# Scratch layouts with 8 KB rows, and the causal mask of the scores moved from TensorE to GpSimd

**Trace summary.** How to read it: one execution, slowest core, us unless ns; L and a number is a source line. 1 busy time by engine, 2 the same in 40 slices (tenths; PEclk the granted TensorE clock), 3 DMA queues, 4 the chain that set the end, 5 groups by cost and what they waited for, 6 DMA issues and landing times.

```text
span 2121.3 us, 25086 instructions
## 1 busy us (share of the span) xinstructions
PE 1901.5 (90%) x9562; PEld 1321.9 (62%) x9562; DVE 1314.1 (62%) x1659; ACT 890.2 (42%) x1191; POOL 345.3 (16%) x300
## 2 busy tenths in 40 slices
PE   4789887899899983699899999999999999989997
PEld 0335445555555552377677777677777777667786
DVE  4566767566566649769468459567459567578110
ACT  4646654477676761361362530262530261432000
POOL 0013433324323500000000001100001100011011
PEclk8889998699999996799999999999999999999999
DMA  7547456999999915357467659577559668669675
GB/s 262 162 110 215 130 150 172 305 293 295 296 287 297 304 40 208 144 194 280 156 255 294 223 174 259 168 288 283 218 171 267 190 252 292 253 163 256 155 184 120
DMA packets 137853, 464.71 MB, mean 219 GB/s; under 512 B 32128, under 2 KB 32768, under 8 KB 120320
## 3 DMA queue, kind: packets, MB, share of 16 engines
q1 hardware_dynamic: 105136, 324.16, 48.3%
q0 software_dynamic: 30432, 128.46, 19.6%
q10 hardware_dynamic: 2160, 10.43, 1.4%
HBM read 323.79 MB, written 139.20 MB: 218 GB/s over the span
## 4 chain that ended last, share of the span: by engine, by line
PE 43%; DVE 10%; ACT 4%; DMA 2%; issue 2%; SPq 0%; POOLq 0%; POOL 0%; DVEq 0%; ACTq 0%
PE ps L1964 15%; PE ps L1770 8%; PE ps L1772 7%; PE ps L1771 7%; DMA up<-up_s_scratch 2%; DVE Y L2290 2%; PE ps L1829 1%; PE ps L1838 1%; ACT L1993 1%; PE ps L1867 1%; DVE hidden L2233 1%; DVE hidden L2239 1%; PE ps L1879 1%; DVE hidden L2236 1%; PE ps L1790 1%
## 5 line engine op out<-in xcount | busy, mean ns | idle before, releaser
L1964 PE MATMUL ps<-XH,sign_half 128*128 128x512 f32 x768 | 305.6, 398 | 4.4 <-DVE product_scaled L2388 4.4
L1964 PE MATMUL ps<-XL,sign_half 128*128 128x512 f32 x768 | 301.0, 392 | 0.0
L1770 PE MATMUL ps<-ZH,up 128*128 128x512 f32 x512 | 204.4, 399 | 14.1 <-DVE ZL L2319 8.9
L1197 ACT ACTIVATE probs<-ps 128x512 f32<-128x512 f32 (+3 forms) x384 | 176.3, 490 | 95.7 <-PE ps L1112 73.9
L1771 PE MATMUL ps<-ZL,up 128*128 128x512 f32 x512 | 200.3, 391 | 0.0
L1772 PE MATMUL ps<-ZH,up 128*128 128x512 f32 x512 | 200.2, 391 | 0.0
L1964 PEld LDWEIGHTS ps<-XH,sign_half 128*128 128x128 f32 x768 | 145.3, 189 | 45.5 <-issue 9.4
L1964 PEld LDWEIGHTS ps<-XL,sign_half 128*128 128x128 f32 x768 | 145.3, 189 | 31.9 <-issue 1.9
L1296 DVE CUSTOM_DVE_ANT_0 masked_scores<-ps,wide_mask 128x128 f32<-128x128 f32 (+3 forms) x256 | 120.7, 486 | 67.2 <-PE ps L1086 66.2
L1127 PE MATMUL ps<-probs,values 128*32 128x512 f32 (+3 forms) x768 | 137.7, 500 | 0.0
L1127 PE MATMUL ps<-probs,ones_sum 128*32 128x512 f32 (+3 forms) x768 | 137.7, 500 | 0.0
(11 more groups left out here) (366 smaller groups left out, 4048.1 us busy)
## 6 DMA issues: line engine op xcount, KB each, us to landing
sign_half<-sign_s_scratch SPq DMA_DIRECT2D x128, 512.0 KB, 5.0
up<-up_s_scratch SPq DMA_DIRECT2D x58, 1024.0 KB, 6.4
proj<-proj_s_scratch SPq DMA_DIRECT2D x58, 640.0 KB, 4.0
X<-in_x_read POOLq DMA_DIRECT2D x16, 1024.0 KB, 9.2
xn_scratch<-X SPq DMA_DIRECT2D x16, 1024.0 KB, 14.8
sign_raw<-in_sign SPq DMA_DIRECT2D x32, 512.0 KB, 5.7
sign_s_scratch<-sign_raw SPq DMA_DIRECT2D x32, 512.0 KB, 6.9
up_s_scratch<-weight_split SPq DMA_DIRECT2D x16, 1024.0 KB, 10.3
```

The source lines that it names most:

```text
L1197: eng.activation(PT[p % NPT][:, e, 0:w], ps[:, score_bank(v, p, e), 0:w], ACT.Exp, scale=HD ** -0.5).then_inc(ex.sem, ex.unit)
L1770: eng.matmul(out_ap, lh, rh, start=start, stop=False, skip_group_check=True)
L1964: mm = eng.matmul(ps[:, sign_bank(m)], s, x[:, n], start=n + w == 0, stop=n == NF - 1 and w == len(operands) - 1, skip_group_check=True)
```

**Timings so far.**

| what | value |
|---|---|
| median of 3 runs | 2123.54 us (2118.36 to 2124.84) |
| the profiled execution | 2123.09 us, span 2121.3 us |
| mean granted clock of TensorE | 0.951 of full speed |
| TensorE busy | 1901.5 us (90%) |
| VectorE, ScalarE, GpSimd busy | 1314.1, 890.2, 345.3 us (62%, 42%, 16%) |
| DMA | 464.71 MB, mean 219 GB/s |

**Reference program.**

```python
def attention(qkv_in, qkv_w, pos):                      # b=2, l=1024, 16 heads of 32, float32
    q, k, v = jnp.split(qkv_in, 3, axis=-1)
    ...
    q = rope(q, pos); k = rope(k, pos)
    scores = jnp.einsum('bqhd,bkhd->bhqk', q, k) / np.sqrt(HD).astype(np.float32)
    mask = jnp.tril(jnp.ones((l, l), dtype=bool))
    scores = jnp.where(mask, scores, jnp.float32(-1e+30))
    p = jax.nn.softmax(scores, axis=-1)
    o = jnp.einsum('bhqk,bkhd->bqhd', p, v)
    return o.reshape(b, l, H)
```

**Modification.**

- q and k scratch is laid out so that a row of a pair (two heads by 1024 tokens) is 8 KB in one piece, and a pair's operands come in 4 transfers in place of 12; two of them read their source twice, by a broadcast. The scratch of the normalized x is laid out by block and partition, also with 8 KB rows, written in four pieces as each is scaled; x's layout and the weights that meet it are reordered on the host to fit.
- The mask products are gone. GpSimd sets the probabilities above the diagonal to zero after the exponential, with one instruction for both heads of each of the 8 diagonal blocks, and the weighing products wait for it. Its cuts for the later phases now stand between two of these, after the fourth block; the larger cuts are divided over several turns, and one goes to ScalarE.
- The last group of weighing products of a pair runs after the first group of scores of the next turn, not ahead of it; the first scores wait for the row maxima of one head at a time.

```diff
-PARTS = ((0, 0, 1), (0, 1, 0))
+PARTS = (((0, 2 * HD, 0), (2 * HD, STACK, 1)), ((0, HD, 1), (HD, STACK, 0)))
-def rows_of_x(t, x_c, c, n):
-
-    q = P // C
-    return (t["X"][c * q:(c + 1) * q, n % 2], x_c[c][:, :, n * T:(n + 1) * T])
+def scaled_piece(t, xn_s, a, n):
+
+    return (t["X"][:, n % 2, a * C:(a + 1) * C], xn_s[n, a].rearrange("c h j t -> (c h) j t"))
 
 
 def operands(tiles, qk_s, n):
 
     b, e = n // (NH // 2), n % (NH // 2) * 2
-    i, row = e // (NH // 2), e % (NH // 2) * (HD // 2)
+    i, g = e // (NH // 2), e % (NH // 2)
     for o in range(2):
-        for j, k in enumerate(PARTS[o]):
-            for half in range(2):
-                at = j * HD + half * (HD // 2)
-                yield (tiles[o][at:at + HD // 2],
-                       qk_s[o, k, b, i, half, row:row + HD].rearrange("(e r) t -> r e t", e=2))
+        for first, last, k in PARTS[o]:
+            src = qk_s[o, k, b, i, :, :, g:g + 2].rearrange("half r e t -> (half r) e t")
+            if last - first > HD:
+                src = src.unsqueeze(0).to_broadcast([(last - first) // HD, HD, 2, L])
+            yield (tiles[o][first:last], src)
...
-                    eng.wait_ge(xn_out[half].sem, xn_out[half].at(n // 2 - 1, C))
-                    eng.wait_ge(rd.sem, rd.at(n - 2, 3 * HC))
+                    eng.wait_ge(xn_out[half].sem, xn_out[half].at(n // 2 - 1, HC))
                     for a in range(HC):
+                        eng.wait_ge(rd.sem, rd.at(n - 2, 2 * HC + a + 1))
...
-                        eng.dma_start(io["qk_s"][OUTPUT[s], k, b, u // 2, u % 2, :, h * T:(h + 1) * T], tile[a][:].bitcast(F32)
+                        eng.dma_start(io["qk_s"][OUTPUT[s], k, b, u // 2, u % 2, :, :, h * T:(h + 1) * T].rearrange("r g t -> g r t"), tile[a][:].bitcast(F32)
...
-                        eng.wait_ge(xn.sem, xn.at(n, X_SCALED + HC))
-                        for c in range(C):
-                            src, dst = rows_of_x(t, io["xn_c"], c, n)
+                        for a in range(HC):
+                            eng.wait_ge(xn.sem, xn.at(n, X_SCALED + a + 1))
+                            src, dst = scaled_piece(t, io["xn_s"], a, n)
...
+        DIAG = [p for p, x in enumerate(SCP) if x[2] == x[1] * P]
+        kept = ev("diagonal_probs_kept", per=len(DIAG))
...
-        WALL_SPLIT_AT, EXPAND_SPLIT_AT = 5, 8
+        WALL_SPLIT_AT, EXPAND_SPLIT_AT = tuple(range(1, 1 + 2 * HC)), (10, 11, 12)
...
+                def cut_wall(k):
+                    a, low = k // 2, k % 2
+                    if k == 0:
+                        eng.wait_ge(wall_in.sem, wall_in.at())
+                    if low:
+                        eng.wait_ge(wall_expand_y_cut.sem, wall_expand_y_cut.at(k=k))
+                        eng.tensor_tensor(ASPLIT[:, a, 1], ARAW[:, a], ASPLIT[:, a, 0].bitcast(F32), ALU.subtract).then_inc(wall_expand_y_cut.sem, wall_expand_y_cut.unit)
+                    else:
+                        eng.tensor_tensor(ASPLIT[:, a, 0], ARAW[:, a], ONE[:].to_broadcast([P, WALL]), ALU.mult).then_inc(wall_expand_y_cut.sem, wall_expand_y_cut.unit)
...
+                def keep(v, p):
+                    eng.wait_ge(ex.sem, ex.at(v, 2 * p + 2))
+                    part = PT[p % NPT][:, :, 0:P]
+                    eng.affine_select(part, part, [[0, 2], [1, P]], ALU.is_ge, 0.0, base=0, channel_multiplier=-1).then_inc(kept.sem, kept.unit)
+
+                def between(n):
                     for e in range(2):
                         cut_weights(n, e)
-                    if n == WALL_SPLIT_AT:
-                        eng.wait_ge(wall_in.sem, wall_in.at())
-                        eng.tensor_tensor(ASPLIT[:, :, 0], ARAW[:], ONE[:].unsqueeze(2).to_broadcast([P, HC, WALL]), ALU.mult).then_inc(wall_expand_y_cut.sem, wall_expand_y_cut.unit)
-                        eng.wait_ge(wall_expand_y_cut.sem, wall_expand_y_cut.at(k=1))
-                        eng.tensor_tensor(ASPLIT[:, :, 1], ARAW[:], ASPLIT[:, :, 0].bitcast(F32), ALU.subtract).then_inc(wall_expand_y_cut.sem, wall_expand_y_cut.unit)
+                    if n in WALL_SPLIT_AT:
+                        cut_wall(WALL_SPLIT_AT.index(n))
+                    if n in EXPAND_SPLIT_AT:
+                        cut_expand(EXPAND_SPLIT_AT.index(n))
+                    if n == PAIRS - 1:
+                        eng.wait_ge(wall_expand_y_cut.sem, wall_expand_y_cut.at(k=2 * HC + 4))
+                        eng.tensor_tensor(YL[:], YIN, YH[:].bitcast(F32), ALU.subtract).then_inc(wall_expand_y_cut.sem, wall_expand_y_cut.unit)
+
+                for n in range(PAIRS + 1):
+                    for p in DIAG:
+                        if front(n - 1):
+                            keep(n - 1, p)
+                        if front(n) and p == TT - 1:
+                            between(n)
...
-                    if p == 0 and e == 0:
-                        eng.wait_ge(row_dve.sem, row_dve.at(v, 2))
-                        eng.wait_ge(row_act.sem, row_act.at(v, 2))
+                    if p == 0:
+                        eng.wait_ge(row_dve.sem, row_dve.at(v, e + 1))
+                        eng.wait_ge(row_act.sem, row_act.at(v, e + 1))
                     past(eng, ex, v, 2 * p + e + 1 - len(SC))
                     bank = score_bank(v, p, e)
-                    diag = q0 == k * P
-                    mm = eng.matmul(ps[:, bank, 0:w], ST[1][v % 3][:, e, k * P:(k + 1) * P], ST[0][v % 3][:, e, q0:q0 + w],
-                                    start=True, stop=not diag, skip_group_check=True)
-                    if diag:
-                        mm = eng.matmul(ps[:, bank, 0:P], t["ident_r"][:], t["masks_r"][:, 0], start=False, stop=True,
-                                        skip_group_check=True)
-                    mm.then_inc(sc.sem, sc.unit)
+                    eng.matmul(ps[:, bank, 0:w], ST[1][v % 3][:, e, k * P:(k + 1) * P], ST[0][v % 3][:, e, q0:q0 + w],
+                               start=True, stop=True, skip_group_check=True).then_inc(sc.sem, sc.unit)
...
+                    if p in DIAG:
+                        eng.wait_ge(kept.sem, kept.at(v, DIAG.index(p) + 1))
...
-                    if front(n - 2):
-                        weigh_group(n - 2, LAST_GROUP)
                     for g in range(NSC // GROUP):
                         for p in group(g):
                             for e in range(2):
-                                if front(n - 1):
+                                if front(n - 1) and p:
                                     score(n - 1, p, e)
                                 for _ in range(MAX_AT[p][e] if front(n) else 0):
                                     maxima(n, m)
                                     m += 1
+                            if front(n - 1) and p == 0:
+                                for e in range(2):
+                                    score(n - 1, p, e)
                         for kind, i in USE_AT[g] if n == PAIRS else ():
                             (wall_sum if kind == "wall" else expansion)(i)
                         for p in group(g):
                             if p in ROW_AT and front(n):
                                 rows(n, ROW_AT[p])
+                        if g == 0 and front(n - 2):
+                            weigh_group(n - 2, LAST_GROUP)
                         if g and front(n - 1):
...
+                def y_round():
+                    eng.wait_ge(const_y_in.sem, const_y_in.at(k=len(consts) + 2))
+                    eng.wait_ge(sc.sem, sc.at(PAIRS - 3, 2 * NSC))
+                    eng.activation(YH[:], YIN, ACT.Copy).then_inc(wall_expand_y_cut.sem, wall_expand_y_cut.unit)
...
-                        eng.dma_start(pieces(v)[b][:], io["xn"][:, c * HC:(c + 1) * HC, tokens(v)]).then_inc(h_in[b].sem, h_in[b].unit)
+                        eng.dma_start(pieces(v)[b][:], io["xn_s"][v, :, c].rearrange("a h j t -> (h j) a t")).then_inc(h_in[b].sem, h_in[b].unit)
...
-    io["qk_s"] = nc.dram_tensor("qk_scratch", [2, 2, B, 2, 2, P, L], F32, kind="Internal").ap()
+    io["qk_s"] = nc.dram_tensor("qk_scratch", [2, 2, B, 2, 2, HD // 2, NH // 2, L], F32, kind="Internal").ap()
...
-    xn = nc.dram_tensor("xn_scratch", [NF, P, B * L], F32, kind="Internal").ap()
-    io["xn"] = xn.rearrange("f p t -> p f t")
-    io["xn_c"] = [xn[c * HC:(c + 1) * HC].rearrange("a (j h) t -> h (a j) t", j=C) for c in range(C)]
+    io["xn_s"] = nc.dram_tensor("xn_scratch", [NB, HC, C, P // C, C, T], F32, kind="Internal").ap()
```

More of the change, by code:

```diff
@@ L109, in setup_phase @@
         idf = ctx.enter_context(nc.sbuf_tensor("ident", [P, P], F32))
-        masks = ctx.enter_context(nc.sbuf_tensor("masks", [P, 2, P], F32))
         loaded = ev("loaded", unit=16)
@@ L114, in setup_phase @@
         loads = [(pos_i[:], io["pos"]), (inv[:], io["inv_freq"]), (gates[:], io["gates"]),
-                 (idf[:], io["ident"]), (masks[:], io["masks"]),
+                 (idf[:], io["ident"]), (t["mask"][:], io["mask"]),
```

(60 more changed lines are left out.)

**Forecast.** TensorE and the DMA were taken to bound attention at once, with TensorE staying the bound. 2123.5 us less 28 and less 10 (4 start of attention, 4 read phase, 2 last turn) gave about 2086 us, range 2062 to 2110.

**Outcome.** New time over old: 1.1364, so slower.

The changed kernel takes 2405.27 us (median of 3, 2402.04 to 2413.95) against 2123.54 us before: a ratio of 1.1364 over the runs compared, 95% interval 1.1332 to 1.1397 (the two medians divided give 1.133). That is 282 us slower, where 2086 us was forecast.

A forecast was written before the change was run, and what follows sets the result against it.

The forecast's parts named there:

- The transfers of the operands: Attention: a pair's 1.5 MB of operands took about 9 us at 168 GB/s and would take 5 us at 300.
- TensorE is the bound, and the mask products are worth 25 to 30 us: Attention: TensorE stays the bound; removing 256 mask products frees 28 to 43 us, of which about 25 to 30 are gained.
- The distance of 0.11 us between two weight loads: TensorE in attention: basis for pricing each removed mask product at 0.11 to 0.17 us, 28 to 43 us in all.
- the narrow blocks: End of a pair: exponentials at 278 ns each pace TensorE; a quarter of the mask products lie there, so not all is gained.
- The DMA must shorten too: Attention: faster operand transfers save 4 us in each of 16 turns, more than TensorE's 2 us, so TensorE stays the bound.
- The read phase: Read phase, before attention: faster writes of x were to save 4 us.
- the 4 us at the start of attention: Start of attention, where TensorE waits for the first operands: 4 us were to be saved.
- The 2 us of the last turn: Last turn of attention: 2 us were to be saved.
- The rival named: Attention: GpSimd's cuts delay zeroing and weighing products, 3 us in each of 16 turns beyond the gain, 2135 us; slower had 0.08.

**Why the prediction was wrong.**

**The transfers of the operands were costed by their number and their row size, and that is what failed.** The prediction said that 1.5 MB of operands, 9 us at 168 GB/s, would take 5 us at 300 GB/s once they came in 4 transfers of 8 KB rows. Two of the four are broadcasts whose outermost size is 2, and such a transfer uses 2 of the 16 DMA engines: a DMA share of 0.12 to 0.13 and 46 to 56 GB/s. The two move 1 MB together (64 rows of 8 KB each), which is an estimated 20 us at 52 GB/s, and a turn of attention (the work on one pair of heads) went from 24.4 to 41.0 us. This is the main cause and it was shown both ways: the broadcasts and their layout alone, in a kernel otherwise as before, gave 2405.40 us, the time of the whole change; the same kernel with the new layout but plain transfers of 32 partitions gave 2117.41 us, and the whole change with such plain transfers 2111.83 us. A transfer with no broadcast but a source in two parts with a gap was as slow (2476.92 us), so it is the outermost size and not the double reading.

The Trainium skill states the rule in "DMA: Bandwidth & Descriptors", in "Rules for kernel authors": an outermost dimension of size c under 16, such as a leading broadcast of c copies, confines the transfer to at most c engines. The traces agree, with the share of 0.12 to 0.13 in the stretches where nothing else moves.

**The loss is larger than the slow transfer.** Transfers issued behind it land late too: the median time to landing of a load of values went from 7.7 to 29.9 us, that of a 1 MB store of cut weights from 10.5 to 27.9 us, and that of a 512 KB store of signs from 6.7 to 15.8 us. SyncE waits for a store of signs before it reloads that tile, 231 us in all from 500 to 960 us. TensorE, idle for some 15 us of each turn, restarts at a granted clock of 0.50, its 1.2 GHz level, and is at full clock again only some 9 us later (in one turn 0.50 from 624 to 639 us, with work again from 633 us, and 1.00 at 642). The start of attention lost 43 us (first exponential at 434.1 us against 391.1); its first operands also come by broadcasts. With plain transfers and all else as in the change it was at 397.3 us, so 37 us of the 43 went with the broadcasts.

**"TensorE is the bound, and the mask products are worth 25 to 30 us": the size failed as well.** With plain transfers, and 14 of the 16 copies of the signs left out so that SyncE hardly waited for the DMA, the kernel took 2108.34 us with the mask on GpSimd and 2114.64 us with it on TensorE. A turn took 22.0 and 22.5 us, and all of attention 369.6 and 378.1 us. The distance of 0.11 us between two weight loads was read as the price of a product; 16 of them would be 1.8 us a turn, and 0.5 us came. Why is not shown. The traces offer this account: TensorE has short waits all along a turn, for VectorE's row maxima (688 ns each) and ScalarE's exponentials, and with the mask products gone it reaches them sooner and waits longer. From 420 to 740 us the waits of its weight loads for these two engines grew from 41 to 63 us, and those of its matmuls from 0.5 to 6 us. But weight loads that are fewer must stand idle for longer, and no run made VectorE or ScalarE faster. A share of 97% busy did not show such waits, because matmuls overlap: one of 512 columns counts as 391 ns of busy time, while in the later phases they follow each other every 0.23 us (429 in the 100 us from 1500 us). The prediction saw such waits at the narrow blocks alone.

**"The DMA must shorten too": right in kind, wrong in size.** In plain transfers of 32 partitions the operands raised the mean rate in attention only from 296 to 308 GB/s. For the 7.2 MB of a turn (91.8 MB in 310 us) that is an estimated 1 us less, where 4 us were forecast. Still, with nothing but these transfers and their layout changed, attention fell from 395.3 to 377.7 us, so the old transfers did lengthen turns. SyncE's waits for its own stores do not show this by themselves, as the faster kernel has them too. From 420 to 740 us, first the kernel before, then the one with the new layout in plain transfers:

```profile
SPq L911 <- DMA sign_s_scratch<-sign_raw: 150.6, 26, 14.1
...
SPq L910 <- DMA sign_s_scratch<-sign_raw: 156.7, 27, 13.8
```

In the second kernel these waits could be taken away (14 of the 16 copies of the signs left out), and attention stayed as it was, 377.7 and 378.1 us: there TensorE and what it waits for were the bound, and not the DMA. With the mask on GpSimd the same step took attention from 378.8 to 369.6 us in the profiled executions. One late transfer is seen there: a sign tile came 4.6 us late, ScalarE and then TensorE stood, and TensorE's granted clock was at half for 7 us. Its turns are 23.0 us in the mean, against 22.0 us without the copies. But that execution was 8 us over its kernel's median. The medians are 2111.83 and 2108.34 us, with the kernel before at 2121.27 and 2117.06 us beside them, so no gain clear of the noise is left.

**The read phase was forecast 4 us faster.** In the kernel with only the layout of q and k and their transfers changed, attention started 6.6 us later. The stores of q and k now have an outermost size of 8 and run at a DMA share near 0.5, and VectorE waited 12.2 us for them in place of 2.8; that this is the reason is read from the trace. The writes of x did become faster (a 1 MB write of the changed kernel landed after 6.4 us in the median, against 14.8 before), but with them and the rest of the change added, attention started only 0.4 us sooner, at 397.3 us. So neither the 4 us of the read phase nor the 4 us at the start of attention came. The 2 us of the last turn were not measured by themselves. The same page of the Trainium skill, in "Why a DMA increments its semaphore by 16 and not by 1", has the count of engines as the largest number up to 16 that divides the size of the slowest dimension that is not 1 on both sides. A share of 0.5 for an outermost size of 8 agrees.

**The rival named was the wrong one.** The prediction feared that GpSimd, now part of the chain, would hold up the products of probabilities and values. Its zeroing takes 407 ns, TensorE shows no wait for it, and with plain transfers the kernels with the mask on GpSimd are the faster ones by 6 us in the medians. Slower by a broadcast was not thought of, and the range of 2062 to 2110 us left no room for it.

What stays open: attention ended 11 us earlier with the layout of q and k alone, yet the median of that kernel is only 4 us lower (an interval that holds zero). In its profiled execution, 7 us over its median, the later phases, whose code is the same, took 13 us more. The runs of the kernel before spread over 16 us, so two single profiles can't settle this. Each of the two slow kernels beside the change itself, the broadcasts alone and the source with a gap, ran once; their 280 and more us stand far above that spread. The two kernels that were compared for the mask also differ in the scratch of x, the order of the products and the cuts; the 0.5 us a turn is what all of these are worth.

**What to carry to other kernels.**

Before merging transfers, look at the outermost size of both sides as they will be issued: a leading broadcast, or a dimension that cannot merge with the next, can turn 16 engines into 2, and then fewer transfers with longer rows are far slower. Two more transfers a pair cost about 0.45 us of issue each and took 293 us off the changed kernel here. And an engine whose matmuls are "97% busy" may still have short waits all along; to price an instruction on it, ask what it would wait for without that instruction.

**What the runs showed of the hardware.**

- Two DMA engines moved 46 to 56 GB/s with 8 KB rows, 23 to 28 GB/s each; with all 16, whole stretches of 2 to 3 us ran at 410 to 439 GB/s.
- A DMA share that stood still at a simple fraction showed the number of engines here: 0.12 to 0.13 for an outermost size of 2, 0.51 for one of 8. Before, with 12 transfers of 16 partitions, the share was full at only 168 GB/s, so a full share does not mean a high rate. Nor does it mean that the DMA is the bound: at 0.95 to 0.97 SyncE hardly waited for it once 14 copies of 1 MB were left out.
- A slow transfer on 2 engines delays those behind it that use all 16: loads of 256 KB landed 29.9 us after their issue in the median, against 7.7 us.
- GpSimd's zeroing above the diagonal takes 407 ns for 128 partitions by 256 float32 elements.
